# Scattering the last codes after the first expert's rows are loaded

**Trace summary.** The page is one execution under the profiler, slowest core; times in us unless marked ns, Lnnn a source line. Parts: engine busy times, 40 slices in busy tenths (PEclk is TensorE's granted clock), DMA queues, the critical chain, the costliest instruction groups (busy, mean ns, idle before and its releaser), DMA issues. The chain is left out here.

```text
span 355.6 us, 6844 instructions
## 1 busy us (share of the span) xinstructions
PE 320.8 (90%) x2460; PEld 255.6 (72%) x2460; DVE 202.3 (57%) x573; ACT 144.3 (41%) x270; POOL 105.0 (30%) x169
## 2 busy tenths in 40 slices
PE   2558999999999999999885999999999999999970
PEld 2357887778878877886654778787878787878750
DVE  4758879888899888888747124232323232323220
ACT  2417777777767676775674010101010102020100
POOL 6010000402207052281767731322223131313140
PEclk9759999999999999999996799999999999999995
DMA  6465757655445446521128311312121212221115
GB/s 219 141 202 158 227 184 224 199 150 151 123 143 170 123 156 181 151 80 26 35 33 338 79 34 35 35 37 30 39 30 39 30 39 33 41 31 12 23 21 138
DMA packets 26008, 36.78 MB, mean 103 GB/s; under 512 B 6880, under 2 KB 21216, under 8 KB 25952
## 3 DMA queue, kind: packets, MB, share of 16 engines
q1 hardware_dynamic: 22000, 31.80, 29.9%
q0 software_dynamic: 3968, 4.48, 7.8%
HBM read 24.18 MB, written 9.00 MB: 93 GB/s over the span
## 5 line engine op out<-in xcount | busy, mean ns | idle before, releaser
L719 DVE TENSOR_REDUCE mraw<-bank 128x2 f32<-128x512 f32 x128 | 84.0, 673 | 8.0 <-PE bank L995 7.5
L995 PE MATMUL bank<-kz,qs 128*128 128x256 f32 x256 | 60.5, 332 | 9.9 <-DMA kz<-ks 6.8
L514 POOL DMA_INDIRECT acc_dram<-work_a,cg x24 | 35.7, 1488 | 103.2 <-DVE work_a L962 83.2
L582 ACT ACTIVATE work_a<-ps_st 128x1024 f32<-128x1024 f32 x64 | 63.0, 1025 | 4.3 <-PE ps_st L1004 4.3
L995 PEld LDWEIGHTS bank<-kz,qs 128*128 128x128 f32 x256 | 41.5, 197 | 19.4 <-issue 4.7
L1194 PE MATMUL ps_st<-work_a,w_sb 128*128 128x288 f32 x192 | 50.5, 406 | 0.0
L1194 PEld LDWEIGHTS ps_st<-work_a,w_sb 128*128 128x128 f32 x192 | 36.5, 190 | 10.1
L1194 PE MATMUL bank<-work_a,w_sb 128*128 128x288 f32 x160 | 42.8, 407 | 0.0
L1004 PE MATMUL ps_st<-q,kz 128*128 128x256 f32 x256 | 37.8, 290 | 0.0
L1194 PEld LDWEIGHTS bank<-work_a,w_sb 128*128 128x128 f32 x160 | 30.3, 190 | 8.3 <-DVE work_a L939 0.4
L1011 PE MATMUL ps_x<-work_a,work_b 128*32 128x256 f32 x496 | 35.9, 388 | 0.0
(11 more groups left out here) (160 smaller groups left out, 464.2 us busy)
## 6 DMA issues: line engine op xcount, KB each, us to landing
w_sb<-in_wts SPq DMA_DIRECT2D x28, 544.0 KB
kz<-ks SPq DMA_DIRECT2D x128, 32.0 KB, 2.2
xs_dram<-zero SPq DMA_DIRECT2D x8, 288.0 KB, 3.4
work_a<-xs_dram SPq DMA_DIRECT2D x8, 288.0 KB, 3.0
w_sb<-in_wts SPq DMA_DIRECT2D x1, 2176.0 KB, 11.1
acc_dram<-x_sb SPq DMA_DIRECT2D x8, 128.0 KB
x_sb<-in_xin SPq DMA_DIRECT2D x1, 896.0 KB, 7.3
cx_sb<-in_ctx SPq DMA_DIRECT2D x1, 896.0 KB, 5.8
```

The lines of the kernel that those rows point to most:

```text
L514: nc.gpsimd.indirect_dma_start(out=acc_dram, out_offset=bass.IndirectOffsetOnAxis(ap=cg[0:many, m, 0:1], axis=0), in_=ys[0:many, m, :], in ...
L582: nc.scalar.activation(es[:, c % 2, 2 * pair:2 * pair + 2, :, :].rearrange("p h k q -> p (h k q)"), ps_st[:, 2 * pair:2 * pair + 2, :].rea ...
L719: V.tensor_reduce(mraw[:, v % 2, h, :], turn_bank(v, h)[:].rearrange("p (k f) -> p k f", k=2), AX, ALU.max).then_inc(S["max_done"], 1)
L995: ins = mm(turn_bank(v, h)[:, qc * L:(qc + 1) * L], lhsT=qs[:, v % 4, qc * P:(qc + 1) * P], rhs=kz[:, v % 4, h, :], start=True, stop=True)
```

**Timings so far.**

| what | value |
|---|---|
| time, median of 3 runs | 357.9 us (357.45 to 358.09) |
| profiled execution: time | 357.53 us |
| profiled execution: span | 355.6 us |
| PE (TensorE) busy | 320.8 us, 90% |
| DVE (VectorE) busy | 202.3 us, 57% |
| ACT (ScalarE) busy | 144.3 us, 41% |
| POOL (GpSimd) busy | 105.0 us, 30% |

**Task.**

```python
x = x + tanh(g_xattn[0]) * xattn(layernorm(x), ctx_2048, ...)
x = x + tanh(g_ffn[0]) * ffn(layernorm(x), gate_w, w1, w2, w3)

def ffn(x):                       # x is (16, 64, 256), 1024 tokens of 256
    scores = xt @ gate_w.T        # 8 experts
    top_w, top_idx = top_k(scores, 2)
    top_w = softmax(top_w)
    combine = zeros((T, E)).at[arange(T)[:, None], top_idx].add(top_w)
    y = zeros_like(xt)
    for e in range(8):
        h = silu(xt @ w1[e].T) * (xt @ w3[e].T)     # 704 hidden
        y = y + combine[:, e:e + 1] * (h @ w2[e].T)
```

**Modification.** In the program of GpSimd, the last group of code scatters waits for the load of the first expert's rows to land. In the program of SyncE, the load of the second expert's rows is issued ahead of the wait for the codes and of the load of the first expert's codes.

```diff
@@ block.sync
             sp.wait_ge(S["rows_out"], 16 * TOPK * NT)
             sp.wait_ge(S["pv_done"], NU)
             load_rows(0, main_rows(0))
+            load_rows(1, main_rows(1))
             sp.wait_ge(S["codes_out"], 16 * TOPK * NT)
             load_codes(0, main_rows(0))
-            load_rows(1, main_rows(1))
             for e in range(1, E):
                 if e + 1 < E:
                     load_rows(e + 1, main_rows(e + 1))
@@ block.gpsimd
             for n in (1, 2):
                 pool.wait_ge(S["pos_done"], n)
                 send_rows(NT - 3 + n)
+            pool.wait_ge(S["xg_in"], 16)
             send_codes(2)
```

**Effect.** Run time stayed within half a per cent, down by 0.46%.

The changed kernel takes 356.3 us (median of 8 runs, 356.09 to 357.21) against 357.85 us for the kernel before (8 runs beside it). The ratio is 0.9954, with a 95% interval of 0.994 to 0.9969: faster by 1.1 to 2.1 us, where 0.3 us was forecast. The profiled execution took 356.24 us against 357.53, with a span of 354.4 us against 355.6.

What follows compares the result with a forecast made beforehand. The prediction took TensorE to be the bound, first waiting for the first expert's rows, then alone almost to the end. Its sum was 357.9 - 0.34, about 357.6 us, with a range of 357.0 to 358.3.

Steps and rivals of the forecast that it cites:

- The load of the first expert's rows will land about 1.4 us earlier: Ahead of the first turn: with the code scatters moved out, expert 0's rows land about 1.4 us earlier, near 202.8 us.
- Only 0.34 us of this reach the end: Ahead of TensorE's first turn: only the 0.34 us idle after the filler's end at 203.94 can go; term -0.34 us.
- The filler can hide part of the gain: Ahead of the first turn: 1.1 us of the earlier landing vanish under TensorE's 28 filler passes, 8.88 us long.
- The later codes cost nothing: After the first turn: codes land at 216.8 to 218.3 us, deadline about 219.3; they fit by 1 us or more.
- The second expert's earlier load meets no wait: At the load of expert 1's rows: issuing it earlier meets no wait on the path; no time was given for it.
- The feared case: First load still 4.4 us, codes 1 us past deadline, TensorE waits: about 358.9 us; slower by over 0.2% had chance 0.15.

**Why the prediction was right and where it was wrong.**

The main cause of the gain: with no code scatter under way when the load of the first expert's rows is issued, the load takes 3.0 us instead of 4.4, and TensorE starts the experts sooner. From the load's issue to TensorE's first turn of the rows it was 4.48 us in the kernel before and 3.30 in the changed one, and the kernel went from 357.85 to 356.3 us. Putting a single scatter back ahead of the load, with all else as changed, brought back a load of 4.8 us and a time of 357.23 us, beside 357.25 for the kernel before.

- *The load of the first expert's rows will land about 1.4 us earlier once no codes are scattered around it.* Right: 4.4 us became 3.0. The reason needs narrowing: it is the scatter under way when the load begins that counts. With all scatters released at the moment of the load's issue, so that two ran beside it, the load took 2.8 us and the kernel 355.76 us, beside 357.25 for the kernel before, though in the traced execution part of that was a load issued earlier.
- *Only 0.34 us of this reach the end, since TensorE's filler ends at 203.94 us and only the idle behind it can be removed.* This is the step that failed: it held the filler's end fixed and read it from one execution. The first turn came 1.44 us sooner, 1.18 of them on the way from the load's issue and 0.26 by an earlier issue in the traced execution, and 1.51 us were left when the output was issued. The filler's end is no fixed point: its length follows TensorE's clock, which came back from 1.2 to 2.4 GHz at a different point of the filler in different executions. The same 28 passes took 8.88 us in the trace of the kernel before, 8.45 in the changed kernel and 7.67 with only the second expert's load moved ahead and the scatters left as before. In that last one the load landed 4.6 us after its issue, the idle was 1.68 us and not 0.34, and the kernel took 357.48 us, beside 357.36 for the kernel before: the turn still waited for the load. Holding the scatters does not explain a clock that came back sooner: with the scatters held and the loads in their old order the passes took 8.84 us in the one trace taken. The execution read for the prediction had a mean granted clock of 0.954; of 38 later executions of the same kernel only 5 were as low as 0.955, and they took no longer than the others. So the landing, not the filler, set the time of the kernel before, and most of its 1.4 us was to be had; the filler takes what it outlasts the landing by, 0.3 us in the trace of the changed kernel.
- *The filler can hide part of the gain.* As a mechanism it is there, but behind the change, not ahead of it. With the scatters held and the loads in their old order, the rows landed 2.9 us after the issue, and the turn started only at 3.94, when the filler ended. Of that kernel's six runs, the two with the lowest clock (0.957 and 0.958) took 360.0 us or more, the others at most 358.86. Of the changed kernel's eight, the one with the lowest clock (0.956) is the longest, 357.21 us, and so it is with the scatters released beside the load (357.02 us at 0.956). Beside the 357.03 to 357.44 us of the kernel before at 0.955, such executions gain little, about what was forecast. None of them was traced, so it is likely, but not shown, that the filler is what they wait for.
- *The later codes cost nothing, as they land over 1 us ahead of their deadline.* Right. Their load was expected at 213.9 us and was issued at 214.29; their last part was issued at 214.72 us and landed 2.3 us later, at about 217.0. VectorE used them from 217.07, right behind its copy of the next rows, with 1.1 us to spare before TensorE's next product, and from the first turn to the second half of the down product TensorE took 16.45 us, against 16.50.
- *The second expert's earlier load meets no wait.* Right, and it is more than harmless: with the scatters held and this load left behind that of the codes, TensorE waited 1.80 us for those rows and the kernel took 358.63 us, beside 357.36 for before.

The feared case, a load as long as ever and codes past their deadline, did not come: with the scatters held the first load never took over 3.0 us in the traces. What stays open is why the kernel before got slower, to 358.5 us, when 4 of its 28 filler passes were taken away; its trace shows the idle grow from 0.34 to 1.29 us, as it should if the load sets the turn, and not where the longer runs lost their time.

**What to carry to other kernels.**

An idle of 0.34 us in one trace is not the most that an earlier transfer can win, if the work ahead of the idle changes its length from run to run: look for its length in a second trace, or see whether the kernel's time follows it. Keep small scatters from being under way when a load begins that the critical engine waits for; here they could run beside it at no cost, so releasing them on the event that issues the load served as well as holding them until it landed (355.76 us beside 357.25, and 356.3 beside 357.85). What is held back pushes what stands behind it in an in-order queue, so move the next urgent load ahead of the wait.

**What the runs showed of the hardware.**

One indirect scatter of 128 codes of 8 bytes each, issued 1.2 us ahead of a load of 288 KB, made that load take 4.8 us instead of 2.7 to 3.0, and for 1.4 us the DMA engines moved under 65 GB/s while in part 90% busy. Two scatters, issued 0.25 and 1.5 us behind the load, did not lengthen it (2.8 us). The Trainium skill ("DMA: Bandwidth & Descriptors", Specifications) says that a transfer under 512 B makes the DMA engine read, modify and write. No run here shows whether that is the reason; a scatter with larger pieces was not tried.
